# Layered adapters on one core: the adapter's first factor turned by VectorE, layer 1's weight of batch 5 turned by TensorE

### Which function is being tuned?

```python
# x: (8, 128, 512); per item b: A = lora_A[i0[b]] (16, 512), Bw = lora_B[i0[b]] (512, 16)
x = x + x @ base_w.T + base_b + (x @ A.T) @ Bw.T
x = x + x @ w1[i1[b]].T                                # (512, 512), picked per item
x = x + x @ w2[i2[b]].T                                # (512, 512), picked per item
x = x + x @ W3.T + b3 + (x @ (2 * mask[b] - 1)) * coeff[b]
```

### Which lines change?

A of items 4 to 7 is loaded as four 16-row pieces of 128 columns, each on its own 32-partition quadrant of a zeroed 128x128 tile, and VectorE's 32x32 transpose turns it. That leaves feature 4p + c on partition p of chunk c, so the base weight, the input activations and the other A are turned with a strided operand (`strided`) to the same order. Item 5 joins `ROWS`: its layer 1 weight comes in 2 KB rows, TensorE turns it (16 transposes), ScalarE and VectorE split it. GpSimd, which did the rest of that weight, no longer does. `layer2(2)` now holds layer 0 of item 4 between its sweeps, some steps change place on ScalarE and VectorE, and the last weight's rest is taken in chunks of 512 columns instead of a half of 1024.

```diff
+        IN_BLOCKS = 4
         BASE, W1, W2, W3 = range(0, 4 * C, C)
...
-        ROWS = (0, 4, 6)
+        ROWS = (0, 4, 5, 6)
...
-        ROW_BANKS = {4: (0, 2, 1, 2), 6: (1, 0, 2, 1)}
+        ROW_BANKS = {4: (0, 2, 1, 2), 5: (1, 0, 2, 1), 6: (1, 0, 2, 1)}
         def row_bank(b, k):
             return ps_wt[ROW_BANKS[b][k]][:]
+        def a_turned(b):
+            return ps_at if b < IN_BLOCKS else a_t[:, :, 0:R]
...
         def load_a(eng, b, i):
-            before(eng, a_tp, b - 1)
-            eng.dma_start(a_raw[b % 2][:], lora_a[bass.ds(i, 1)].rearrange("a r d -> (a r) d")).then_inc(a_ld[b % 2], 16)
+            if b < IN_BLOCKS:
+                before(eng, a_tp, b - 1)
+                eng.dma_start(a_raw[b % 2][:], lora_a[bass.ds(i, 1)].rearrange("a r d -> (a r) d")).then_inc(a_ld[b % 2], 16)
+            else:
+                eng.wait_ge(a_zero, 2)
+                before(eng, a_block_tp, b - IN_BLOCKS - 1)
+                for q in range(P // Q):
+                    src = lora_a[bass.ds(i, 1), :, q * P:(q + 1) * P].rearrange("a r i -> (a r) i")
+                    eng.dma_start(a_blocks[b % 2][q * Q:q * Q + R], src).then_inc(a_block_ld[b % 2], 16)
...
                 if b in ROWS:
-                    load_row_units(w1_raw[b % 2], w1, 1, b, w1_rows_ld)
+                    load_row_units(w1_raw[b % 2], w1, 1, b, w1_rows_ld[b % 2])
                 else:
...
             def a_round(b):
-                act.wait_ge(a_tp, b + 1)
+                act.wait_ge(*((a_tp, b + 1) if b < IN_BLOCKS else (a_block_tp, b - IN_BLOCKS + 1)))
                 before(act, h_mm, b)
-                nc.scalar.activation(lora_at[:, :, :, 0:R], ps_at.unsqueeze(2).broadcast_to([P, C, 3, R]),
+                nc.scalar.activation(lora_at[:, :, :, 0:R], a_turned(b).unsqueeze(2).broadcast_to([P, C, 3, R]),
                                      ACT.Copy).then_inc(a_hi_ok, 1)
...
             w1_round(3, 1)
-            signs(2, [1])
             h_round(4)
+            signs(2, [1, 2])
+            b_round(5)
             x3_copy(2)
-            signs(2, [2, 3])
-            b_round(5)
+            signs(2, [3])
             x_round(0, 5)
...
             x_round(0, 6)
-            w1_round(5, 0)
-            w1_round(5, 1)
             a_round(6)
+            for k in range(C):
+                row_round(5, k)
             x_round(1, 5)
...
             x_round(1, 7)
-            signs(6, [2, 3])
+            signs(6, [2])
+            w2_round(7, 0)
             x3_copy(6)
-            w2_round(7, 0)
             w2_round(7, 1)
+            signs(6, [3])
             x_round(2, 7)
...
-            def last_w2_rest(h):
-                a, e = halves[h]
-                dve.wait_ge(w2_hi_ok, 2 * (LAST - 1) + h + 1)
-                nc.vector.tensor_tensor(w2_lo[:, a:e], w2_t[:, a:e], w2_hi[:, a:e].bitcast(F32), ALU.subtract).then_inc(w2_lo_ok, 1)
+            def last_w2_rest(c):
+                dve.wait_ge(w2_hi_ok, 2 * LAST)
+                nc.vector.tensor_tensor(w2_lo[:, c], w2_t[:, c], w2_hi[:, c].bitcast(F32), ALU.subtract).then_inc(last_lo_ok, 1)
             def a_rest(b):
                 dve.wait_ge(a_hi_ok, b + 1)
-                nc.vector.tensor_tensor(lora_at[:, :, :, R:2 * R], ps_at.unsqueeze(2).broadcast_to([P, C, 3, R]),
+                nc.vector.tensor_tensor(lora_at[:, :, :, R:2 * R], a_turned(b).unsqueeze(2).broadcast_to([P, C, 3, R]),
                                         lora_at[:, :, :, 0:R].bitcast(F32), ALU.subtract).then_inc(a_lo_ok, 1)
+            def a_turn(b):
+                dve.wait_ge(a_block_ld[b % 2], 16 * (P // Q) * ((b - IN_BLOCKS) // 2 + 1))
+                nc.vector.transpose(a_t[:], a_blocks[b % 2][:].rearrange("p (j c) -> p c j", c=C)).then_inc(a_block_tp, 1)
...
             half = [range(a, e) for a, e in halves]
+            for raw in a_blocks:
+                nc.vector.memset(raw[:], 0.0).then_inc(a_zero, 1)
             x_rest(0, 0)
...
             h_rest(3)
+            a_turn(4)
             b_turn(4)
...
             w1_turn(3, half[1])
+            h_rest(4)
+            m3_add(2, [0, 1])
             x3_out(2)
-            m3_add(2, [0, 1])
-            h_rest(4)
+            a_turn(5)
             b_turn(5)
...
             x2_out(4)
+            a_turn(6)
             b_turn(6)
             w2_turn(4, half[0])
             h_rest(5)
             w2_turn(4, half[1])
-            w1_turn(5, half[0])
             x_rest(2, 4)
-            w1_turn(5, half[1])
             x_rest(0, 6)
             a_rest(6)
+            for k in range(C):
+                row_rest(5, k)
             x_rest(1, 5)
...
             row_rest(6, 1)
+            a_turn(7)
             b_turn(7)
...
             m3_add(5, [3])
+            h_rest(7)
             w1_turn(7, half[0])
-            h_rest(7)
             w1_turn(7, half[1])
             x_rest(2, 6)
             m3_add(6, [0, 1])
             y_out(5)
             x_rest(1, 7)
+            w2_turn(7, half[0])
+            x3_out(6)
+            w2_turn(7, half[1])
             m3_add(6, [2, 3])
-            x3_out(6)
-            w2_turn(7, half[0])
-            w2_turn(7, half[1])
             x2_out(7)
-            last_w2_rest(1)
+            last_w2_rest(C // 2)
             x_rest(2, 7)
+            last_w2_rest(C // 2 + 1)
             m3_add(7, [0, 1])
...
         def _(pe):
+            def strided(rows, c):
+                return rows.rearrange("p (k c) -> p c k", c=C)[:, c]
...
                     for c in range(C):
-                        last = nc.tensor.transpose(bank[:, c, :], raw[:, k, c * P:(c + 1) * P], ident[:])
+                        part = strided(raw[:, k], c) if n == BASE else raw[:, k, c * P:(c + 1) * P]
+                        last = nc.tensor.transpose(bank[:, c, :], part, ident[:])
                     last.then_inc(unit_tp, 1)
             def row_turn(b, k):
                 if b in ROWS:
-                    pe.wait_ge(w1_rows_ld[k], 16 * rows1(b))
+                    pe.wait_ge(w1_rows_ld[b % 2][k], 16 * sum(j in ROWS for j in range(2 - b % 2, b + 1, 2)))
                     bank = ROW_BANKS[b][k]
...
                 for c in range(C):
-                    last = nc.tensor.transpose(xt_bank(l)[:, c, :], rows[:, c * P:(c + 1) * P], ident[:])
+                    part = strided(rows, c) if l == 0 else rows[:, c * P:(c + 1) * P]
+                    last = nc.tensor.transpose(xt_bank(l)[:, c, :], part, ident[:])
                 last.then_inc(x_tp[l], 1)
...
                 for c in range(C):
-                    last = nc.tensor.transpose(ps_at[:, c, :], a_raw[b % 2][:, c * P:(c + 1) * P], ident[0:R, 0:R])
+                    last = nc.tensor.transpose(ps_at[:, c, :], strided(a_raw[b % 2][:], c), ident[0:R, 0:R])
                 last.then_inc(a_tp, 1)
...
-            def layer2(b):
+            def layer2(b, between=None):
                 pe.wait_ge(x_hi_ok[2], b + 1)
                 for h, (a, e) in enumerate(halves):
                     pe.wait_ge(*((unit_hi, W2 + C) if b == 0 else (w2_hi_ok, 2 * b - 1 + h)))
                     sweep(layer2_bank(b), x_hi[2], w2_hi, range(a, e), opens=True)
                 pe.wait_ge(x_lo_ok[2], b + 1)
                 sweep(layer2_bank(b), x_lo[2], w2_hi)
+                if between:
+                    between()
                 for h, (a, e) in enumerate(halves):
-
-                    pe.wait_ge(*((unit_lo, W2 + C) if b == 0 else (w2_lo_ok, 2 * b if b == LAST else 2 * b - 1 + h)))
+                    if b == 0:
+                        pe.wait_ge(unit_lo, W2 + C)
+                    elif b == LAST and h == 1:
+                        pe.wait_ge(last_lo_ok, C // 2)
+                    else:
+                        pe.wait_ge(w2_lo_ok, 2 * b - 1 + h)
                     last = sweep(layer2_bank(b), x_hi[2], w2_lo, range(a, e), closes=True)
...
             x0_turn(4)
-            a_turn(4)
             x2_turn(2)
             layer3(1)
             x1_turn(3)
-            layer2(2)
-            layer0(4, lambda: x3_turn(2))
-            layer1(3)
+            layer2(2, lambda: layer0(4, None))
+            layer1(3, lambda: x3_turn(2))
             x0_turn(5)
-            a_turn(5)
             x2_turn(3)
...
             x2_turn(4)
+            x0_turn(6)
+            row_turn(5, 0)
+            row_turn(5, 1)
+            row_turn(5, 2)
             for t in range(6, NB):
-                x0_turn(t)
-                a_turn(t)
+                if t > 6:
+                    x0_turn(t)
                 row_turn(t - 1, 3)
                 layer3(t - 3)
                 x1_turn(t - 1)
```

More of the change, by code:

```diff
@@ L67, in adapter_chain @@
         a_raw = [sb(f"a_raw{s}", [R, D]) for s in range(2)]
+        a_blocks = [sb(f"a_blocks{s}", [P, P]) for s in range(2)]
+        a_t = sb("a_t", [P, C, Q])
         lora_at = sb("lora_at", [P, C, 3, 2 * R], F32R)
@@ L103, in adapter_chain @@
         w2_first_ld = [sem(f"w2_first_ld{h}") for h in range(2)]
```

(6 more changed lines are left out.)

### Where does the old version spend its time?

The page is one execution under the profiler, slowest core; times in us unless marked ns, Lnnn a source line. Parts: engine busy times, 40 slices in busy tenths (PEclk is TensorE's granted clock), DMA queues, the critical chain, the costliest instruction groups (busy, mean ns, idle before and its releaser), DMA issues.

```text
span 146.7 us, 2442 instructions
## 1 busy us (share of the span) xinstructions
PE 137.6 (94%) x700; PEld 102.8 (70%) x700; DVE 107.0 (73%) x175; ACT 96.0 (65%) x149; POOL 71.9 (49%) x46
## 2 busy tenths in 40 slices
PE   5989999899999999989999999988999989998992
PEld 5868977788657885668668885757857865773671
DVE  0378724977887679878697989587775995898751
ACT  3485917589894697489577468955875468848410
POOL 1313040869654924977475019981761194906000
PEclk9999999999999999999999999999999999999999
DMA  4979999999999999999999999999999999910012
GB/s 147 264 256 367 256 220 336 179 201 288 193 225 306 179 207 199 313 201 226 373 320 202 199 262 337 201 228 393 243 193 210 324 202 204 324 57 0 0 71 72
DMA packets 37446, 32.93 MB, mean 224 GB/s; under 512 B 2552, under 2 KB 28152, under 8 KB 37434
## 3 DMA queue, kind: packets, MB, share of 16 engines
q1 hardware_dynamic: 36528, 31.86, 92.5%
q10 hardware_dynamic: 826, 0.66, 1.9%
q0 software_dynamic: 80, 0.26, 0.8%
HBM read 30.68 MB, written 2.10 MB: 223 GB/s over the span
## 4 chain that ended last, share of the span: by engine, by line
SPq 28%; PE 27%; DMA 15%; DVE 15%; issue 10%; ACT 3%; ACTq 0%; DVEq 0%
DMA w_own<-in_L_cond_weight_dram 14%; SPq L272 9%; DVE w_t L662 7%; PE ps L1018 6%; SPq L251 4%; PE ps L943 4%; PE ps_xt L898 3%; SPq L260 2%; SPq L243 2%; SPq L266 2%; SPq L298 2%; SPq L234 2%; ACT w_hi L441 2%; DVE m L711 2%; DVE x_lo L653 2%
## 5 line engine op out<-in xcount | busy, mean ns | idle before, releaser
L364 POOL TENSOR_TENSOR w_lo<-w_t,w_hi 128x1024 fp32r<-128x1024 f32 x23 | 54.6, 2391 | 34.9 <-ACT w_hi L441 34.9
L441 ACT ACTIVATE w_hi<-w_t 128x1024 fp32r<-128x1024 f32 x24 | 25.3, 1059 | 8.0 <-DVE w_t L662 7.8
L486 ACT ACTIVATE ps_wt<-m,coeff_neg,coeff_two 128x512 f32<-128x512 int32 x32 | 23.9, 774 | 4.0 <-DVE m L711 3.1
L1018 PE MATMUL ps<-m,x_t 128*128 128x512 f32 x56 | 25.9, 594 | 0.0
L653 DVE TENSOR_TENSOR x_lo<-ps_xt,x_hi 128x512 fp32r<-128x512 f32 x24 | 16.2, 682 | 11.8 <-ACT x_hi L430 11.7
L711 DVE TENSOR_TENSOR m<-ps_wt,w_t 128x512 f32<-128x512 f32 x32 | 21.3, 683 | 4.3 <-ACT ps_wt L486 4.1
L376 POOL TENSOR_TENSOR b_stack<-b_t,b_stack 32x512 fp32r<-32x512 f32 x8 | 12.4, 1548 | 22.0 <-ACT b_stack L465 22.0
L662 DVE STREAM_TRANSPOSE w_t<-w_own 128x512 f32<-128x512 f32 x32 | 20.5, 682 | 1.8 <-DMA w_own<-in_L_cond_weight_dram 1.8
L898 PE MATMUL ps_xt<-ident,x_n 128*128 128x128 f32 x128 | 20.0, 281 | 0.4 <-DVE x_n L706 0.3
L898 PEld LDWEIGHTS ps_xt<-ident,x_n 128*128 128x128 f32 x128 | 15.0, 144 | 6.2 <-issue 2.6
L430 ACT ACTIVATE x_hi<-ps_xt 128x512 fp32r<-128x512 f32 x24 | 14.2, 597 | 6.8 <-PE ps_xt L898 6.8
(11 more groups left out here) (97 smaller groups left out, 235.6 us busy)
## 6 DMA issues: line engine op xcount, KB each, us to landing
w_own<-in_L_cond_weight_dram SPq DMA_DIRECT2D x40, 256.0 KB, 7.4
m<-in_mask_Bx4096x_ik_dram SPq DMA_DIRECT2D x32, 256.0 KB, 5.8
base_raw<-in_L_cond_weight_dram SPq DMA_DIRECT2D x16, 256.0 KB, 7.4
w_own<-in_L_cond_weight_dram SPq DMA_DIRECT2D x4, 512.0 KB, 5.8
x_n<-in_x_dram SPq DMA_DIRECT2D x7, 256.0 KB, 6.4
out_dram<-y_n SPq DMA_DIRECT2D x7, 256.0 KB, 6.9
base_raw<-_L_cond_base_weight_dram SPq DMA_DIRECT2D x4, 256.0 KB, 3.8
w_raw<-in_L_cond_W_dram SPq DMA_DIRECT2D x4, 256.0 KB, 9.1
```

The source lines that it names most:

```text
L364: nc.gpsimd.tensor_tensor(lo[:, a:e], t_[:, a:e], hi[:, a:e].bitcast(F32), ALU.subtract).then_inc(lo_ok, 1)
L441: nc.scalar.activation(dst[:, a:e], src[:, a:e], ACT.Copy).then_inc(ok, 1)
L486: nc.scalar.activation(sign_bank(c), mask_raw[b % 3][:, c], ACT.Identity, scale=coeff_two[:, b:b + 1], bias=coeff_neg[:, b:b + 1]).then_in ...
L1018: last = nc.tensor.matmul(layer3_bank(b), x3_t[b % 2][:, c], m3[b % 3][:, c], start=(c == 0), stop=(c == C - 1))
```

### How fast was the old version?

| | us |
|---|---|
| timed, median of 3 runs | 156.7 (152.39 to 156.92) |
| the profiled execution's own time | 149.4 |
| its span | 146.7 |
| TensorE busy | 137.6 (94%) |
| VectorE busy | 107.0 (73%) |
| ScalarE busy | 96.0 (65%) |
| GpSimd busy | 71.9 (49%) |

### Did it help?

Run time went up by 4.6%.

The changed kernel takes 158.3 us (median of 4 runs, 156.02 to 160.88), the kernel before, beside it, 154.87 (4 runs): 1.046 times as long, 95% interval 1.033 to 1.060. Slower. (The two medians alone give 1.022.)

What follows compares the result with a forecast made beforehand. TensorE was taken to bound the kernel from about 37 us on, transfer engines nearly as full. Terms +0.3 +2.0 -0.95 -0.6 -0.95 summed to about zero; with possible transfer savings in timed runs, 155.0 us, range 150.5 to 158.5.

Steps and rivals of the forecast that it cites:

- it stalls some 2 us: Before batch 5's row turn 3, TensorE arrives near 89.7 us, its bank is freed about 91.7: +2.0 us.
- +0.3 us of turns: On TensorE, four adapter turns per item go (1.4 us off) and sixteen weight turns come (1.7 us on).
- Strided operands are free: Strided stationary operands of TensorE's turns were taken to cost nothing; no row of the trace before had one.
- The transfer wait of 0.95 us is absorbed: TensorE's transfer wait at 99.66 us vanishes into the stall at batch 5's row turn 3: -0.95 us.
- The wait of 0.61 us for the adapter's low part goes: The subtraction making the adapter's low part moves ahead, so the wait for it disappears: -0.6 us.
- Splitting the last subtraction removes the 0.96 us wait: Splitting the last 2.35 us subtraction starts the low part of x 1.2 us earlier: -0.95 us.
- The shorter transfers may save 1 to 2 us of the timed runs: 1 MB of weight in 2 KB rows instead of 512 B pieces: 2.8 us at 370 GB/s, 5.2 at 200.
- the rival that transfers limit the timed runs: Batch 5's wait hides in transfer waits, shorter transfers and tail pay in full: 152 us; faster by over 2% had 0.30.

### Why was the prediction wrong?

The forecast was no change: 155.0 us, range 150.5 to 158.5, with a chance of 0.12 for slower by over 2%. The kernel takes 158.3, in the range by 0.2 us, but 4.6% (3.3 to 6.0) slower than before. That the number lies in the range is luck: the range was wide, and the mechanism that it stands for, a loss and a gain that cancel, is not what happened.

**The main cause** is one wait of TensorE and the clock it loses there. Row turn 3 of batch 5 may write its PSUM bank only when VectorE has done with row 0. In the changed kernel TensorE stands idle for 3.71 us ahead of it, then runs most of layer 3 at a granted clock of 0.50, and its eight matmuls take 5.29 us instead of 3.70. With only that turn moved behind layer 3 the kernel took 152.7 us beside 152.4 before; with the turn in its place, on the same chip and with fewer transfers, 157.6. Between those two the spans differ by 6.2 us, of which the wait is 3.46 and the slower layer 3 is 2.45.

**Step that failed: "it stalls some 2 us".** The forecast followed ScalarE's roundings and one subtraction of VectorE up to the release of the bank, and added the 2 us that came out to its sum as the whole price. The place and the reason of the wait were named rightly: for the rows alone, with the adapter's factor still turned by TensorE, the wait was 1.60 us and the kernel took 153.3 beside 152.4. Two terms were left out.

- The sum went from ScalarE's rounding straight to the first row's subtraction on VectorE. Ahead of that stands the subtraction for the adapter's low part. It used to read PSUM and SBUF and took 0.32 to 0.36 us. The change makes it read the turned factor from SBUF, so both operands lie there, and it was held until GpSimd's subtraction ended: 1.93 us in the changed kernel, 1.75 in another run, 0.35 when GpSimd was made to wait. With GpSimd made to wait TensorE's wait was 2.06 us, about the forecast; the hold is the other 1.4 to 1.65 of the 3.46 and 3.71. The Trainium skill, page "SBUF — State Buffer", section "SBUF: two separate sides", says that VectorE and GpSimd share one pair of ports to SBUF, that an operation of VectorE with two SBUF inputs and one of GpSimd that reads SBUF lock each other out of it, and that the one that starts later stands still until the other has ended. By that rule, the traces agree.
- A wait of TensorE was priced at its length. Behind 3.71 and 3.46 us of idle time the granted clock fell to 0.50 and cost another 1.6 and 2.45 us in layer 3. The Trainium skill, page "TensorE: Matmul & The Clock Gate", section "HAM oscillation — how this bites in real kernels", describes waits for data after which the next matmuls start at the half clock. The runs here agree for the long waits; behind about 2 us it fell in one profile (1.93) and not in another (2.06).

**"+0.3 us of turns"** is of the right size for the weight (0.46 us from start to start for four transposes, forecast 0.43). **"Strided operands are free"** was wrong in small: loading the adapter's 16x128 stationary takes 207 ns strided and 136 plain, so four turns take 0.65 us against 0.42, and a turn of the input 0.47 from start to start against 0.38. Over the kernel that is some 2 us at most, an estimate (four times 0.23, eight times 0.1, and the base weight's turns).

**"The transfer wait of 0.95 us is absorbed"** held: no run with the rows shows that wait beyond the stall, and from layer 3 of item 3 to that of item 4 took 16.6 us with the rows alone, 18.3 before.

**"The wait of 0.61 us for the adapter's low part goes"** held: from layer 3 of item 4 to that of item 5 took 14.76 us before and 13.88 after, and this wait is gone.

**"Splitting the last subtraction removes the 0.96 us wait"** held for that wait and brought nothing. From layer 3 of item 5 to that of the last item took 18.61 us before, 18.89 in the changed kernel and 18.72 with the turn late. A new wait of 1.38 to 1.39 us stands where TensorE turns the last item's layer 2 input. The new order puts VectorE's last additions to item 6's mask weights (`m3_add`) directly ahead of the addition that makes that input, and ScalarE's last signs of item 6, which they need, behind both roundings of the last weight. In the changed kernel:

```profile
142.10 0.69 DVE L735 TENSOR_TENSOR m<-ps_wt,w_t 128x512 f32<-128x512 f32 x1 [1.22 <-ACT ps_wt L505]
...
143.45 0.66 PE L936 MATMUL ps_xt<-ident,x_n 128*128 128x128 f32 x4 [1.39 <-DVE x_n L726]
```

The 2.35 us that the forecast took for work were also partly waiting: it was a subtraction of two SBUF operands that began while GpSimd worked, and half of it in the changed kernel takes 0.68.

**What the forecast did not look at** is the new order around layer 2 of item 2. From layer 3 of item 1 to that of item 2 took 16.09 us before and 17.93 with the turn late (17.94 with fewer transfers; 19.13 in the changed kernel's profile). TensorE waits there 1.24 us for the low part of the adapter's product and 0.25 and 1.18 for the next activations. The adapter's subtraction for item 4 is held there too (1.89 us against 0.32). VectorE begins to turn the next weight 6.09 us after layer 3 of item 1 instead of 5.39, so an estimate of the hold's part is at most 0.7 us of the 1.8; the new order and the hold were not tried apart.

**"The shorter transfers may save 1 to 2 us of the timed runs"** found no support, and with it the rival that transfers limit the timed runs and the change is clearly faster: the rows alone cut the packets from 37,446 to 35,911, and the time did not fall (153.3 against 152.4). Nor are the three more transfers per item that the adapter's pieces need the cause of the loss: without them the kernel took 157.6 us beside 152.4 before.

Open: with the adapter's subtraction moved behind the rows, or GpSimd held back for it, the wait shrank from about 3.5 to 2 us, yet the kernels took 154.3 and 155.3 us beside 149.8 before, with unclear verdicts. What the hold alone costs in time is therefore not shown; what the whole wait costs is. Where TensorE must wait about 2 us, these runs do not say how often the clock goes with it.

### What carries over to other kernels?

When an operand moves from PSUM to SBUF, price every VectorE operation that reads it again: if its other operand is in SBUF and GpSimd works at that time, it may last until GpSimd's instruction ends. Follow a wait through every instruction that stands ahead of the releasing one on its engine, and give a wait of several us on TensorE a second price, the matmuls behind it at half clock (here 1.6 to 2.45 us on top of 3.5 to 3.7). Where a wait can't be avoided, put work that is ready ahead of it: one moved line of order took back nearly all of the loss here.

### What did the runs show of the hardware?

- A subtraction of 128x192 on VectorE takes 0.32 to 0.36 us with one operand in PSUM, GpSimd at work or not, and with both in SBUF up to 1.93 us when it starts while GpSimd subtracts. The held cases end just behind a GpSimd instruction (98.12 behind 97.90 in the changed kernel; 96.25 behind 96.03 with the turn late). Where VectorE started first, it took 0.34 us (at 78.58 in the changed kernel, GpSimd at 78.66), and GpSimd's pair of subtractions took 5.06 us instead of about 4.7.
- The granted clock fell to 0.50 with idle stretches of TensorE of 3.71, 3.46, 3.13 and 1.93 us, and stayed 1.00 behind 1.60 and 2.06 us. It stayed low for some 3.4 to 6 us of work.
- A strided stationary operand (every fourth float32) loads in 207 to 209 ns where the plain one takes 136 to 140 (16x128: 207 and 136, below; 128x128: 209 and 140, the base weight's last four loads; its twelve before them took 218 and 203, and all 128 loads of the turned activations, 32 of them now strided, 158 and 144 on average). In the lines below (TensorE's weight loads: shapes, count, busy us, mean ns) the kernel before comes first, the changed one second.

```profile
L930 PEld LDWEIGHTS ps_lora<-ident,a_raw 16*128 16x128 f32 x32 | 2.6, 136 | 1.5 <-issue 1.5
```

```profile
L968 PEld LDWEIGHTS ps_lora<-ident,a_raw 16*128 16x128 f32 x16 | 2.2, 207 | 0.8 <-issue 0.5 <-DMA a_raw<-in_L_cond_lora_A_w_dram 0.2
```
